# Hybrid attention, spiking FFN and rotary attention in one kernel: first row tiles in halves, small statistics on GpSimd, new orders

### What does this kernel compute?

```
x = x + linear_attention(layernorm(x))        # 16 heads of 8, phi = elu + 1, then Wproj and a bias
x = x + spiking_ffn(layernorm(x))             # relu(x W_fc)^2 W_proj, then 5 steps of a spiking neuron
x = x + rotary_attention(layernorm(x))        # one head of 128, causal mask with one extra column
x = x + spiking_ffn(layernorm(x))             # the same FFN weights again
```

### Which lines change?

- Norm 0 now has five jobs, of 2, 2, 4, 4 and 4 tiles, and the DMA of `x` is cut in the same way. The lane's buffers keep their groups of four tiles, and `kv` waits only for the tiles that it reads.
- The weights of the first attention are centred too (`centre-0`, a product on PE into bank P1), so `norm-0-g` no longer subtracts the mean: on DVE it is one `tensor_tensor` for the whole job, and `norm-0-1` and `norm-0-2` run on ACT, a scaled copy for each tile. `w_lo-0` moves from POOL to DVE.
- `row_sum-i` moves from DVE to POOL: an add where there are two partial sums, and a power of -1 in place of the reciprocal.
- For the FFN's norms the `bn_aggr` on DVE goes; POOL merges the two halves that `bn_stats` leaves, in five small instructions more for each job.
- `WARM_UP` is 8 instead of 16.
- All four lists are written anew. On POOL `vnext_zero` comes first, `bias-0` stands ahead of `rstd-0-3`, and `ids`, `bias-1`, `bias-2` and `bias-3` follow `rstd-0-4`. `y-2`, `y-3` and `y-8`, `sq-0-0`, `sq-1-0` and others move to DVE, `sq-4-0`, `sq-4-1`, `sq-3-2`, `pt_copy-0-0` and others to ACT.

```diff
-NORM_JOBS = [GROUPS, MLP_JOBS[0], GROUPS, MLP_JOBS[1]]
+NORM_JOBS = [[(0, 2), (2, 2)] + GROUPS[1:], MLP_JOBS[0], GROUPS, MLP_JOBS[1]]
+J0 = len(NORM_JOBS[0])
-WARM_UP = 16
+WARM_UP = 8
...
 "pe"
-keep_warm-3 turn-0-0 keep_warm-4 kv-0-0 q-0 turn-0-1 kv-0-1 turn-0-2 kv-1-0 q-1 turn-0-3 kv-1-1 kv-2-0 q-2 acc-0
-kv-2-1 kv-3-0 acc-1 kv-3-1 acc-2 q-3 acc-3 centre-1 ao-0 ao-1 at-0 centre-2 pr-0 at-1 turn-1-0 ao-2 f1-0-0 turn-1-1
+centre-0 turn-0-0 keep_warm-3 turn-0-1 keep_warm-4 kv-0-0 kv-0-1 turn-0-2 q-0 turn-0-3 kv-1-0 q-1 kv-1-1 turn-0-4
+kv-2-0 q-2 kv-2-1 kv-3-0 kv-3-1 acc-0 acc-1 acc-2 q-3 acc-3 centre-1 ao-0 ao-1 centre-2 at-0 pr-0 at-1 turn-1-0 ao-2
...
 "act"
+norm-0-1 w_hi-0 hi-0-0 hi-0-1 norm-0-2 kv_exp-0-0 hi-0-2 kv_exp-0-1 q_exp-0 hi-0-3 kv_exp-1-0 q_exp-1 hi-0-4
...
 "dve"
+stats-0-0 stats-0-1 norm-0-0 stats-0-2 w_lo-0 lo-0-0 lo-0-1 stats-0-3 stats-0-4 norm-0-3 lo-0-2 k_phi-0-0 k_phi-0-1
+norm-0-4 lo-0-3 q_phi-0 k_phi-1-0 lo-0-4 k_phi-1-1 k_phi-2-0 k_phi-2-1 k_phi-3-0 k_phi-3-1 q_phi-1 q_phi-2 diag
...
+spike-2-3 stats-1-4 lo-1-4 spike-2-4 xf-2 sin-0 cos-0 rot-0-1 rot-0-0 stats-2-1 y-3 qk_lo-0-0 qk_lo-0-1 lo-2-1
...
+spike-6-4 stats-3-4 sq-8-1 xf-6 pt_copy-15-2 sq-8-3 y-7 spike-7-0 spike-7-1 spike-7-2 spike-7-3 spike-7-4 y-8
+spike-8-0 spike-8-1 o-15 xf-7 spike-8-2 stats-3-5 sq-9-0 spike-8-3 sq-9-1 spike-8-4 xf-8 y-9 spike-9-0 spike-9-1
...
 "pool"
-centre ids rstd-0-0 rstd-0-1 w_lo-0 rstd-0-2 bias-0 rstd-0-3 rstd-1-0 bias-1 sq-0-0 bias-2 sq-1-0 vnext_zero rstd-1-1
-bias-3 rstd-1-2 lo-1-3 rstd-1-3 rstd-2-0 sq-3-3 sq-3-2 sq-4-0 rstd-1-4 sq-4-1 rstd-2-1 sq-4-2 lo-2-2 rstd-2-2 lo-3-0
+vnext_zero centre rstd-0-0 rstd-0-1 rstd-0-2 bias-0 rstd-0-3 rstd-0-4 ids bias-1 bias-2 bias-3 rstd-1-0 rstd-1-1
+rstd-1-2 lo-1-3 rstd-1-3 rstd-2-0 sq-3-3 rstd-1-4 rstd-2-1 sq-4-2 row_sum-0 row_sum-1 row_sum-2 row_sum-3 lo-2-2
...
 rstd (POOL), for the FFN's norms
+                        near, apart = mom[:, n, ts, 0], mom[:, n, ts, 1]
+                        nc.gpsimd.tensor_tensor(apart, stat[:, n, ts, 1], stat[:, n, ts, 4],
+                                                ALU.subtract).then_inc(apart_ready[n], 1)
+                        nc.gpsimd.tensor_tensor(near, stat[:, n, ts, 2], stat[:, n, ts, 5],
+                                                ALU.add).then_inc(near_ready[n], 1)
+                        nc.gpsimd.tensor_tensor(apart, apart, apart, ALU.mult).then_inc(apart_ready[n], 1)
+                        nc.gpsimd.tensor_scalar(near, near, 1.0 / C, EPS_LN, ALU.mult, ALU.add).then_inc(near_ready[n], 1)
+                        nc.gpsimd.tensor_scalar(apart, apart, 0.25, None, ALU.mult).then_inc(apart_ready[n], 1)
+                        nc.gpsimd.tensor_tensor(veps[:, n, ts], apart, near, ALU.add).then_inc(veps_ready[n], 1)
...
 norm (ACT)
+                    for t in range(nt):
+                        k = t0 + t
+                        last = nc.scalar.activation(xn[:, j % 2, t, :], xs[:, k, :], ACT.Copy, scale=rstd[:, n, k:k + 1])
...
 row_sum (POOL)
+                        nc.gpsimd.tensor_tensor(total, psums[:, i, 0:1], psums[:, i, 1:2], ALU.add).then_inc(ps_ready, 1)
+                    nc.gpsimd.tensor_tensor(rsum[:, i:i + 1], total, mone[:, 0:1], ALU.pow).then_inc(rs_ready, 1)
...
 norm (DVE)
-                    for t in range(nt):
-                        k = t0 + t
-                        last = nc.vector.tensor_scalar(xn[:, j % 2, t, :], xs[:, k, :], mom[:, n, k, 0:1],
-                                                       rstd[:, n, k:k + 1], ALU.subtract, ALU.mult)
+                    nc.vector.tensor_tensor(
+                        xn[:, j % 2, 0:nt, :], xs[:, t0:t0 + nt, :],
+                        rstd[:, n, t0:t0 + nt].unsqueeze(2).to_broadcast([P, nt, C]), ALU.mult)
```

More of the change, by code:

```diff
@@ L126 @@
[L126 to L130, removed]
@@ L159 @@
-k_phi-1-0 q_phi-0 lo-0-3 q_phi-1 k_phi-1-1 q_phi-2 k_phi-2-0 k_phi-2-1 k_phi-3-0 k_phi-3-1 diag q_phi-3 heads-0
-heads-1 w_lo-1 w_lo-2 x1-0 stats-1-0 lo-1-0 stats-1-1 heads-2 lo-1-1 x1-1 sq-0-2 stats-1-2 y-0 spike-0-0 spike-0-1
-x1-2 lo-1-2 heads-3 sq-1-3 spike-0-2 stats-1-3 spike-0-3 spike-0-4 sq-2-2 xf-0 y-1 spike-1-0 spike-1-1 spike-1-2
-spike-1-3 spike-1-4 xf-1 stats-2-0 spike-2-0 spike-2-1 lo-2-0 x1-3 spike-2-2 stats-1-4 lo-1-4 spike-2-3 spike-2-4
-cos-0 sin-0 rot-0-0 rot-0-1 xf-2 stats-2-1 qk_lo-0-0 qk_lo-0-1 lo-2-1 score_copy-0-0 score_copy-1-0 spike-3-0
@@ L169 @@
-stats-2-3 lo-2-3 row_sum-7 o-7 score_copy-9-0 score_copy-9-1 stats-3-1 row_sum-8 score_copy-9-2 sq-5-3 lo-3-1 o-8
-cos-3 sin-3 score_copy-10-0 rot-3-0 score_copy-10-1 score_copy-10-2 rot-3-1 qk_lo-3-0 row_sum-9 qk_lo-3-1 y-5 o-9
-score_copy-11-0 pt_copy-10-0 row_sum-10 score_copy-11-1 spike-5-0 score_copy-11-2 score_copy-11-3 pt_copy-10-2
-spike-5-1 o-10 score_copy-12-0 row_sum-11 spike-5-2 score_copy-12-1 spike-5-3 score_copy-12-2 pt_copy-11-2
-score_copy-12-3 o-11 score_copy-13-0 stats-3-2 spike-5-4 score_copy-13-1 lo-3-2 score_copy-13-2 score_copy-13-3 sq-6-3
@@ new lines @@
+score_copy-6-0 score_copy-6-1 qk_lo-2-0 qk_lo-2-1 o-5 spike-4-4 score_copy-7-0 score_copy-7-1 xf-4 score_copy-7-2 o-6
+score_copy-8-0 score_copy-8-1 score_copy-8-2 stats-2-3 lo-2-3 sq-5-2 o-7 score_copy-9-0 score_copy-9-1 pt_copy-8-0
+score_copy-9-2 pt_copy-8-1 lo-3-1 stats-3-1 o-8 cos-3 sin-3 score_copy-10-0 rot-3-0 rot-3-1 pt_copy-9-1
+score_copy-10-1 score_copy-10-2 qk_lo-3-0 qk_lo-3-1 o-9 score_copy-11-0 score_copy-11-1 pt_copy-10-1 sq-6-1
+score_copy-11-2 score_copy-11-3 pt_copy-10-2 spike-5-0 o-10 spike-5-1 score_copy-12-0 spike-5-2 score_copy-12-1
@@ L484, in _ @@
                     g = step[1]
-                    pool.wait_ge(*done["norm", 0, g])
+                    for j, (t0, _) in enumerate(NORM_JOBS[0]):
+                        if t0 // TG == g:
+                            pool.wait_ge(*done["norm", 0, j])
                     if g == 0:
```

201 lines of the change are left out of this document (113 added, 88 removed).

### Where does the old version spend its time?

How to read it: one execution, slowest core, us unless ns; L and a number is a source line. 1 busy time by engine, 2 the same in 40 slices (tenths; PEclk the granted TensorE clock), 3 DMA queues, 4 the chain that set the end, 5 groups by cost and what they waited for, 6 DMA issues and landing times.

```text
span 188.4 us, 3886 instructions
## 1 busy us (share of the span) xinstructions
PE 177.7 (94%) x1270; PEld 157.6 (84%) x1270; DVE 149.4 (79%) x472; ACT 111.2 (59%) x257; POOL 48.6 (26%) x65
## 2 busy tenths in 40 slices
...
DMA packets 9825, 5.96 MB, mean 32 GB/s; under 512 B 447, under 2 KB 9422, under 8 KB 9806
## 3 DMA queue, kind: packets, MB, share of 16 engines
...
HBM read 4.66 MB, written 1.05 MB: 30 GB/s over the span
## 4 chain that ended last, share of the span: by engine, by line
PE 74%; DVE 14%; issue 4%; ACT 3%; DMA 2%; POOL 1%; DVEq 0%; ACTq 0%; POOLq 0%
PE bank_o L1117 15%; PE bank_m L1047 12%; PE bank_p L1105 7%; PE bank_s L907 6%; PE bank_s L909 5%; PE bank_s L908 5%; PE bank_h L907 3%; PE bank_h L909 3%; PE bank_h L908 3%; PE bank_m L942 3%; PE bank_h L978 2%; DVE rsin L384 2%; DVE xn L699 2%; DMA id_sb<-in_ident 2%; DVE stat L677 1%
## 5 line engine op out<-in xcount | busy, mean ns | idle before, releaser
L1117 PE MATMUL bank_o<-vone,pt 128*128 128x128 f32 x272 | 35.9, 274 | 0.0
L1117 PEld LDWEIGHTS bank_o<-vone,pt 128*128 128x128 f32 x272 | 34.3, 191 | 0.9
L1047 PE MATMUL bank_m<-wd,hid 128*128 128x128 f32 x256 | 32.2, 276 | 0.6 <-DVE y L769 0.4
L1047 PEld LDWEIGHTS bank_m<-wd,hid 128*128 128x128 f32 x256 | 30.9, 192 | 2.0 <-DVE y L769 0.8
L473 POOL TENSOR_SCALAR veps<-mom 128x4 f32<-128x4 f32 (+2 forms) x19 | 7.1, 371 | 96.3 <-DVE mom L681 96.0
L611 ACT ACTIVATE relu<-bank_h 128x512 f32<-128x512 f32 (+1 forms) x40 | 20.0, 511 | 11.0 <-PE bank_h L909 9.5
L666 ACT COPY pt<-bank_p 128x512 f32<-128x512 f32 (+3 forms) x31 | 16.1, 531 | 13.1 <-PE bank_p L1105 12.9
L789 DVE SCALAR_TENSOR_TENSOR spiked<-y,spiked 128x512 bf16<-128x512 f32 (+1 forms) x36 | 22.1, 613 | 0.6
L907 PE MATMUL bank_s<-kh,qh 128*128 128x512 f32 (+3 forms) x43 | 17.7, 412 | 0.9 <-ACT vone L646 0.4
L677 DVE BATCH_NORM_STATS2 stat<-xs 128x6 f32<-128x128 f32 x64 | 14.2, 281 | 3.5 <-DMA xs<-in_x 3.4
L657 ACT ACTIVATE kphi<-kphi,negm 128x1024 f32<-128x1024 f32 (+4 forms) x12 | 11.3, 938 | 7.0 <-DVE negm L866 7.0
...
## 6 DMA issues: line engine op xcount, KB each, us to landing
...
```

Of the source, the lines that this page charges most:

```text
L1047: last = nc.tensor.matmul(MB[:, C * t:C * t + C], hid[:, j % 2, m, P * t:P * t + P], wd[:, m, :], start=(m == 0), stop=(m == M - 1))
L1117: last = nc.tensor.matmul(O[:, C * (i % TG):C * (i % TG) + C], pt[:, n % 3, P * b:P * b + P], v[:, k, :], start=(k == 0), stop=(k == i))
```

### How long did it take before?

| | us |
|---|---|
| median of three runs (lowest, highest) | 191.12 (190.76, 191.35) |
| the profiled execution, its own time | 190.59 |
| its span | 188.4 |
| PE busy, weight loads busy | 177.7, 157.6 |
| DVE, ACT, POOL busy | 149.4, 111.2, 48.6 |

### What was expected?

DVE, ahead of PE, paces 24 to 87 us; chains of single waits bind start and end, PE is full between. +0.9 - 0.3 - 1.9 + 0 + 0.2 = -1.1, from 191.12 to 190.0 us; range 188.3 to 192.5.

### Faster or slower?

Run time went down by 0.6%.

The changed kernel took 189.98 us (median of 20 runs, 188.8 to 190.91). The kernel before took 191.34 us in the same comparison (20 runs, 190.38 to 191.85). The ratio is 0.994, with a 95% interval of 0.9922 to 0.9958: faster by about 1.2 us. In a second comparison it was 0.9921 (0.9902 to 0.9939), about 1.5 us. The forecast was 190.0.

A forecast was written before the change was run, and what follows sets the result against it.

The forecast's parts named there:

- The opening, +0.9: Start up to `kv-1-0`: `rstd-0-3` stands behind `bias-0` on POOL, so `kv-1-0` starts at 14.8, 0.9 us later.
- the bound of a loss of 0.2: Opening: if the bias lands early, `bias-0` starts when `norm-0-2` is done, estimated 10.0, and only 0.2 us is lost.
- Rival 3: Shared port, 13.90 to 24.25 us: bias additions on POOL stop DVE twice, costing 2.6 us, giving 192.6; chance 0.15.
- 24 to 56 us, -0.3: That stretch: DVE loses 16 aggregates, 1.5 us, of which PE gains 0.3 us; bounds 0 and -0.8.
- 56 to 87 us, -1.9: That stretch, where DVE sets the pace: two reliefs of DVE sum to -1.9 us; bounds -0.9 and -3.0.
- The first of its two terms: 56 to 87 us: `sq-4-0` goes to ACT, `sin-0` no longer stretches, and 0.84 us comes back on DVE in full.
- The second, 1.05 for the row sums and `pt_copy-0-0`: 56 to 87 us: DVE loses `pt_copy-0-0` (0.29) and `row_sum-0` to `row_sum-4` (five times 0.15), about 1.05 us.
- 87 to 179.5 us, 0: That stretch: PE has no gap, so its order can only be kept or lost: 0, bound up to +0.6 us.
- the tail, +0.2: From `o-15` to `y-9`: `xf-7` now stands behind `o-15` on DVE, +0.2 us; bounds -0.3 and +0.6.
- Row sums on POOL at no cost: POOL's row sums, 0.59 for a power, cost nothing as long as none stands behind a POOL step that waits.
- The clock, a rival with 0.06: Opening: PE idles nearly 3 us before 14.1 or warms up late; half clock costs 3 us, giving 193.0; chance 0.06.
- Rival 2: 56 to 87 us: ACT's wait replaces DVE's, so the stretch gives only -0.5 us, total 191.4; chance 0.19.

The follow-up runs named there:

- a0: The changed kernel timed again with no edit: 190.03 us, ratio 0.9921 to the kernel before.
- d2: The changed kernel with `sq-6-0` moved from POOL to ACT, behind `pt_copy-9-0`: 189.96 us, ratio 0.9913 to the kernel before.
- a3: The changed kernel with `bias-1` and `bias-2` behind `rstd-1-0` and `bias-3` behind `rstd-1-1` on POOL: 189.93 us, ratio 0.9911 to the kernel before.
- b2: The changed kernel with the FFN norms' statistics merged on DVE by `bn_aggr` again: 190.75 us, ratio 0.9947 to the kernel before.
- b3: The kernel before with only `sq-4-0` moved from POOL to ACT, behind `relu-4-0`: 190.85 us, ratio 0.9955 to the kernel before.
- d1: The changed kernel with `sq-4-0` put back from ACT to POOL, behind `sq-3-3`: 190.74 us, ratio 0.9956 to the kernel before.
- b1: The changed kernel with all row sums back on DVE, each just ahead of its `o`: 189.65 us, ratio 0.9901 to the kernel before.
- d3: The changed kernel with eight constant matmuls ahead of `turn-0-3`, row sums back on DVE and `sq-6-0` on ACT: 189.66 us, ratio 0.991.
- d4: The changed kernel with 16 warm-up matmuls instead of 8: 190.89 us, ratio 0.9944 to the kernel before.

### Why was the prediction right or wrong?

The time was right (190.0 forecast, 189.98 measured), and part of that is luck. Its terms were not all right, the largest had the wrong sign, and the errors cancelled.

1. **The opening, +0.9: wrong, with one fact and the baseline wrong.** The durations held: 1.29, 0.23 with 1.04, 0.69, then 0.6 from `turn-0-3` to `kv-1-0`. The start did not. I wrote that `bias-0` waits for `norm-0-2` and kept 10.77 because the bias's DMA would land at 10.67. By the code it waits for `norm-0-0` and `norm-0-1` only, so the bound of a loss of 0.2 stood on a wait that isn't there. And the row of 10.77 shows no wait; POOL had been busy until 10.64, so it says nothing of when the DMA landed. Measured: 10.22 with a DMA wait, 8.83 without, and `kv-1-0` from 13.50 (a0) to 15.37 (d2), two kernels that differ only behind it. I took one execution's landing time for a constant. And I took 13.89 for the kernel before, and laid my -1.1 on the median as if only 0.53 of something else lay between the two. By the spans the usual start there is 15.1. Against that the changed kernel's 14.4 is a gain of some 0.7, where I had a loss of 0.9.
2. **A term that I had only as a rival: the port in 13.9 to 24.** Two meetings with `bias-1` and `bias-2` stretch `q_phi-0` and `k_phi-1-0` and make `kv-1-0` to `acc-3` 9.95 instead of 9.47, +0.48 (undone by a3). Rival 3 named the place and the steps; its price of 2.6 was five times too high, since `lo-0-4` still came nearly in time.
3. **24 to 56 us, -0.3: measured -0.14** (`acc-3` to `qkv-0-1`, 32.75 in a0 against 32.89). Within its bounds. b2 shows that the statistics' move is worth more than that by itself, 0.43; the rest of the new order takes some of it.
4. **56 to 87 us, -1.9: measured -1.24** (`qkv-0-1` to `turn-3-0`, 28.67 against 29.91), or -1.50 read on to `tqk-2-0` (37.24 against 38.74). The first of its two terms was right. I said 0.84 for `sq-4-0`; b3 gives 0.78 at `tqk-0-0`, 0.96 at the end and 0.74 in the median, d1 0.67, 0.97 and 0.7 the other way round. The second, 1.05 for the row sums and `pt_copy-0-0`, was the failed step: b1 finds 0.09 for the row sums there. `pt_copy-0-0`, 0.29 of it, was not tried by itself. DVE was busy for 29.49 of 31.20 us, but not with what PE waited for.
   The port was read from one stretched instruction in the earlier trace rows. The Trainium skill ("SBUF — State Buffer", "Who interferes with whom") has it as a rule, that the one that starts first keeps the port. The traces agree in five places: 2.06 against 1.22 (`sin-0`, `sin-3`), 2.07 (`cos-0`), 1.75 against 0.69 (`norm-0-3`), 1.50 against 0.41 (`k_phi-1-0`).
5. **87 to 179.5 us, 0, and the tail, +0.2: together measured +0.19** (`turn-3-0` to the end, 102.43 against 102.24). The tail itself gave 0: `f2-8-0` to `f2-10-0` is 7.42 against 7.43, and from there to the end 5.01 against 5.08. So the +0.2 belongs to the late stretch. Three things act in it: `sin-3` now meets `sq-6-0` (0.57 by d2), while the row sums (0.32) and the statistics (0.64) off DVE pay here. They don't add up to +0.19, so other moves of the new order cost here too; none was tried. That PE has no gap, so that nothing can be gained, was too simple a reading of a busy time of 92.28 of 92.30.
6. **Row sums on POOL at no cost: right.** In the groups of the changed kernel's trace, a power took 0.54 at the median. With the row sums on DVE (b1) the way from `kv-1-0` to the end is 0.41 longer:

```profile
L569 POOL TENSOR_TENSOR rsum<-psums,mone x9: 537/542/1202, 70.5 to 107.8; 128x1 f32<-128x1 f32 x9
L569 POOL TENSOR_TENSOR rsum<-psum_all,mone x7: 537/545/874, 118.3 to 169.4; 128x1 f32<-128x1 f32 x7
```

7. **The clock, a rival with 0.06: it happened in 2 of the 11 traces of the changed kernel and its variants with 8 warm-up matmuls.** Both had the longest stands before `turn-0-3`, 1.92 and 2.57; the others had 1.15 at the most. It cost 1.06 and not 3. The Trainium skill ("TensorE: Matmul & The Clock Gate", Part 1) has the slow level as the default that activity lifts; the traces agree in so far as the stand came before the fall.
8. **Outside the span** there was no term, and none was needed for this change: 1.9 before and 1.8 after in the median. In single executions of before it is 1.7 to 2.5, in d3 and d4 up to 3.0; the two traces of the kernel before, with 2.2 and 2.5, have more than the median of 1.9. What it is wasn't found.

Rival 2, that ACT takes DVE's place as the one waited for, was wrong: ACT is busy for 22.02 of 31.20 in 56 to 87 us, and `tqk-0-0` and `s-0-0` follow PE's own work.

By these numbers, at full clock: +0.48 - 0.14 - 1.24 + 0.19 = -0.71 from `kv-1-0` on. With some -0.7 for the opening and -0.1 outside that makes -1.5, where the ratios and medians say -1.2 to -1.5. I had -1.1: 1.6 too high for the opening, and 1.3 too low for all behind it. I was also lucky in the base: the three runs that I started from had a median of 191.12, the 20 have 191.34.
